# Reordered steps of a three-layer transformer kernel: query blocks before transposes, seven of eight head pairs projected early, key weights by converting transfers

## The diff under test

The first layer's key weights come by converting transfers from POOL, as the value weights do, and ACT's `wk_scale` goes; the factor 10 / (2 pi) that it applied is put into the first normalisation (`ln`, `root`), and taken back out of the values by scaled gate vectors. SyncE issues the next rows' loads ahead of the weight transfers that stood before them. In step 6, four query blocks precede the first pair of transposes instead of two following them, and the second half of `vv_out` moves from step 7 to step 6; ACT's `stat1`, `qk_out` and `turned1` are reordered to match. After the last attention product, four blocks of the last output projection are summed over seven pairs of heads ahead of the wait for the eighth, in banks that `wob_bank` gives.

```diff
...
@@ -305,6 +304,12 @@
         def ring(u):
             return RING[:, (u % 3) * 8192:(u % 3) * 8192 + 8192]
+
+        def wob_bank(r):
+
+            if 2 <= r < 6:
+                return PS2[(r - 2) // 2][:, (r % 2) * 512:(r % 2) * 512 + 512]
+            return PE2[r % 2]
         WSRC = {"wo": woa_s, "ff": wsg_s, "vv": wvb_s, "q": wq_s, "k": wkb_s, "wob": wob_s,
                 "out": wsg_s}
@@ -375,13 +380,7 @@
             for t in range(4):
                 load_x(0, t)
             s.dma_start(out=IDENTB[:], in_=identb_d).then_inc(d_id, 16)
-            for h in range(4):
-                if h > 0:
-                    s.wait_ge(d_wv[h - 1], 16)
-                s.dma_start(
-                    out=WSTAGE.rearrange("p (g c) -> p g c", c=1024)[:, :, h * 256:h * 256 + 256],
-                    in_=wk_d.rearrange("(g p) c -> p g c", p=128)[:, :, h * 256:h * 256 + 256]
-                ).then_inc(d_wk[h], 16)
+            s.wait_ge(d_wv[2], 16)
             for t in range(4):
                 load_x(1, t)
             s.dma_start(out=BVO[:], in_=bv_d).then_inc(d_bv, 16)
@@ -413,14 +412,14 @@
                     s.wait_ge(v_ff, j * 8 + 2 * t + 2)
                     s.dma_start(out=x2_s[j * 512 + t * 128:j * 512 + t * 128 + 128, :],
                                 in_=xt(j, t)).then_inc(d_x2[t], 16)
-                if k == 1:
-                    keep_w(3)
-                load_w(5 * k - 1)
                 if j < 2:
                     for t in range(4):
                         s.wait_ge(v_ap[2], j * 4 + t + 1)
                         s.wait_ge(d_x2[t], j * 16 + 16)
                         load_x(j + 2, t)
+                if k == 1:
+                    keep_w(3)
+                load_w(5 * k - 1)
                 for t in range(4):
                     if t == 2:
                         if k == 3:
@@ -515,8 +514,14 @@
                 g.wait_ge(a_sq, n_sq1(k, t) + 2 if n == 0 else (n_sq2, n_sq3)[n - 1](k, t) + 1)
                 chained(g.tensor_tensor(t0, s1[:, :, 0], s1[:, :, 1], ALU.add))
                 chained(g.tensor_scalar(m, t0, 1.0 / D, None, ALU.mult))
-                chained(g.tensor_tensor(t0, m, m, ALU.mult))
-                chained(g.tensor_scalar(t1, S2[:, o:o + 2], 1.0 / D, 1e-5, ALU.mult, ALU.add))
+                if n == 0:
+                    chained(g.tensor_scalar(t0, t0, TPI / PH / D, None, ALU.mult))
+                    chained(g.tensor_tensor(t0, t0, t0, ALU.mult))
+                    c2 = (TPI / PH) ** 2
+                else:
+                    chained(g.tensor_tensor(t0, m, m, ALU.mult))
+                    c2 = 1.0
+                chained(g.tensor_scalar(t1, S2[:, o:o + 2], c2 / D, c2 * 1e-5, ALU.mult, ALU.add))
                 chained(g.tensor_tensor(t1, t1, t0, ALU.subtract))
                 g.tensor_tensor(r, t1, NHALF[:], ALU.pow).then_inc(p_ln[n], 1)
                 g.wait_ge(p_ln[n], (k - (n == 0)) * 2 + i + 1)
@@ -525,8 +530,12 @@
                 i = q % 4
                 g.wait_ge(v_mv, q + 1)
-                chained(g.tensor_scalar(RS4[:, i:i + 1], MV4[:, 2 * i + 1:2 * i + 2], 1e-5,
-                                        None, ALU.add))
+                if q < 4:
+                    chained(g.tensor_scalar(RS4[:, i:i + 1], MV4[:, 2 * i + 1:2 * i + 2], 1e-5,
+                                            (TPI / PH) ** 2, ALU.add, ALU.mult))
+                else:
+                    chained(g.tensor_scalar(RS4[:, i:i + 1], MV4[:, 2 * i + 1:2 * i + 2], 1e-5,
+                                            None, ALU.add))
                 g.tensor_tensor(RS4[:, i:i + 1], RS4[:, i:i + 1], NHALF[:, 0:1], ALU.pow
                                 ).then_inc(p_r4, 1)
@@ -550,20 +559,22 @@
                 g.memset(VST[:, i * 1536:i * 1536 + 1536].rearrange(
                     "p (n c) -> p n c", c=192)[:, :, 64:128], 1.0).then_inc(p_one, 1)
-            def cast_wv(h):
-                g.dma_start(
-                    out=WV.rearrange("p (g c) -> p g c", c=1024)[:, :, h * 256:h * 256 + 256],
-                    in_=wv_d.rearrange("(g p) c -> p g c", p=128)[:, :, h * 256:h * 256 + 256]
-                ).then_inc(d_wv[h], 16)
+            def cast_kv(h):
+
+                for w, w_d, d_w in ((WK, wk_d, d_wk), (WV, wv_d, d_wv)):
+                    g.dma_start(
+                        out=w.rearrange("p (g c) -> p g c", c=1024)[:, :, h * 256:h * 256 + 256],
+                        in_=w_d.rearrange("(g p) c -> p g c", p=128)[:, :, h * 256:h * 256 + 256]
+                    ).then_inc(d_w[h], 16)
             g.wait_ge(d_x[0], 16)
-            cast_wv(0)
+            cast_kv(0)
             for t in range(4):
                 root(t)
             for h in range(1, 4):
                 g.wait_ge(d_wv[h - 1], 16)
-                cast_wv(h)
-            g.wait_ge(a_wk, 4)
+                cast_kv(h)
+            g.wait_ge(d_wv[3], 16)
             cast_w(ring(0), woa_d, d_rc[0])
             cast_w(ring(1), wts_d, d_rc[1])
             g.wait_ge(a_rot, 9)
@@ -663,7 +674,7 @@
                 if s == 0:
                     t_.wait_ge(a_tr, n_tr1(k, 3) + 1)
                 if k == 0 and s % 2 == 0:
-                    t_.wait_ge(a_wk, s // 2 + 1)
+                    t_.wait_ge(d_wk[s // 2], 16)
                 if k * 8 + s > 0:
                     t_.wait_ge(v_fr, k * 8 + s)
                 wide8(PKV[:, 0:512], WK, s * 128, XN1[k % 2]).then_inc(t_kr, 1)
@@ -805,21 +816,16 @@
                             vv(j, 2)
                             vv(j, 3)
                     if s == 6:
+                        for b in range(4 if k > 0 else 0):
+                            qk("q", j, b)
                         if k < NCH - 1:
                             turn_pair(0, k + 1, 0)
-                        if k > 0:
-                            qk("q", j, 0)
-                            qk("q", j, 1)
                     elif s == 7:
-                        if k > 0:
-                            qk("q", j, 2)
-                            qk("q", j, 3)
-                        if k < NCH - 1:
-                            turn_pair(0, k + 1, 2)
                         if k > 0:
                             qk("q", j, 4)
                             qk("q", j, 5)
                         if k < NCH - 1:
+                            turn_pair(0, k + 1, 2)
                             kr(k + 1, 0)
                             vp(k + 1, 0)
                         if k == 0:
@@ -933,7 +939,26 @@
                 if g > 0:
                     av(2 * g - 2)
                     av(2 * g - 1)
-            for n in range(2 * NE - 40, 2 * NE):
+
+            def last_wob(r, part):
+
+                ins = rows8(wob_bank(r), OT2[1], r // 2, ring(ring_of("wob", 0)), r % 2, part)
+                if part[-1] == 7:
+                    ins.then_inc(t_e, 1)
+
+            t_.wait_ge(v_nm, 62)
+            for r in range(4):
+                if r < 2:
+                    t_.wait_ge(v_e, NE - 21 + r)
+                last_wob(r, range(7))
+            t_.wait_ge(v_nm, 64)
+            for r in range(4):
+                last_wob(r, range(7, 8))
+            for r in range(4, 8):
+                if r >= 6:
+                    t_.wait_ge(v_e, NE - 25 + r)
+                last_wob(r, range(8))
+            for n in range(2 * NE - 24, 2 * NE):
                 half_piece(n)
@@ -943,6 +968,8 @@
             v.memset(CNT[:, 1:2], 1.5707963267948966).then_inc(v_ini, 1)
             v.wait_ge(d_c, 32)
             v.tensor_single_scalar(FB[:], VECS[:, 32:40], 1.0 / TPI, ALU.mult).then_inc(v_fb, 1)
+            v.tensor_single_scalar(VECS[:, 16:32], VECS[:, 16:32], TPI / PH, ALU.mult
+                                   ).then_inc(v_ini, 1)
             v.wait_ge(v_fb, 1)
             v.tensor_single_scalar(R512[:, 0:8], FB[:], 512.0, ALU.mult).then_inc(v_r5, 1)
             v.wait_ge(v_r5, 1)
@@ -1126,9 +1153,9 @@
                         if s in (4, 5):
                             ff_res(j, 2 * s - 8)
                             ff_res(j, 2 * s - 7)
-                        elif s in (6, 7):
-                            vv_out(j, 2 * s - 12)
-                            vv_out(j, 2 * s - 11)
+                        elif s == 6:
+                            vv_out(j, 0)
+                            vv_out(j, 1)
                     if k < NCH - 1 and s == 7:
                         apply(0, k + 1, 2)
                         apply(0, k + 1, 3)
@@ -1144,6 +1171,9 @@
                         elif s in (4, 5):
                             apply(2, j, 2 * s - 8)
                             apply(2, j, 2 * s - 7)
+                        elif s == 6:
+                            vv_out(j, 2)
+                            vv_out(j, 3)
                     if k < NCH - 1 and s == 6:
                         apply(0, k + 1, 0)
                         apply(0, k + 1, 1)
@@ -1187,7 +1217,7 @@
             def piece(m):
                 kind, t, h = e_kind(m)
```

(42 more changed lines are left out.)

## The computation

```python
x = x + attn_a(layernorm(x), Wk, Wv, Wo, gate, freqs)   # phasor memory, below
x = x + layernorm(x) @ sign(weight).T
x = x + attn_b(layernorm(x), Wq, bq, Wk, bk, Wv, bv, Wo, bo)  # causal, 16 heads of 64
x = x + layernorm(x) @ sign(weight).T

def attn_a(x, Wk, Wv, Wo, gate, freqs):
    k = exp(1j * 10 * (x @ Wk)); v = x @ Wv          # 16 heads of 64
    rotors = exp(1j * t * freqs)
    pos   = real(cumsum(v * rotors) * conj(rotors)) / sqrt(t)
    assoc = real(cumsum(v * conj(k shifted by one row)) * k) / sqrt(t)
    return (pos * gate[:, 0] + assoc * gate[:, 1]) @ Wo
```

## The kernel as it stood

| | us |
|---|---|
| Time before, median of 3 (range) | 968.01 (967.78 to 975.81) |
| Time of the profiled execution | 968.65 |
| Span of its slowest core (others from 961.3) | 967.1 |
| PE busy | 806.1 (83%) |
| DVE busy | 618.6 (64%) |
| ACT busy | 600.8 (62%) |
| POOL busy | 197.7 (20%) |

### Profiler output for the unedited kernel

One profiled execution on the slowest core, in us unless ns is written; L12 is line 12 of the kernel. 1 busy time (PEld: TensorE's weight loads), 2 busy tenths in 40 slices (PEclk: granted clock), 3 DMA queues, 4 the chain that ended last, 5 costly groups with the idle time before them and its releaser, 6 DMA issues.

```text
span 967.1 us, 14598 instructions; the slowest of 8 cores (961.3 to 967.1 us)
## 1 busy us (share of the span) xinstructions
PE 806.1 (83%) x4128; PEld 344.4 (36%) x4128; DVE 618.6 (64%) x986; ACT 600.8 (62%) x841; POOL 197.7 (20%) x345
## 2 busy tenths in 40 slices
PE   1755687759998799987978789988889999999976
PEld 1311333324443344433424334433333333333333
DVE  5698969967798767988418854466334532563255
ACT  3788357565475644753245566676888888888810
POOL 2002111212011220111014311153033122430010
PEclk9978798988999989999989999999999999999989
DMA  8849607788582759617789214320121012100102
GB/s 214 216 81 206 102 1 150 253 240 153 149 237 99 235 150 184 209 74 202 239 234 306 72 44 153 110 104 6 55 93 56 12 44 88 44 2 23 64 2 87
DMA packets 43005, 120.80 MB, mean 125 GB/s; under 512 B 3504, under 2 KB 22960, under 8 KB 39728
## 3 DMA queue, kind: packets, MB, share of 16 engines
q1 hardware_dynamic: 32528, 105.19, 34.0%
q0 software_dynamic: 10400, 14.68, 10.9%
HBM read 97.32 MB, written 39.32 MB: 141 GB/s over the span
## 4 chain that ended last, share of the span: by engine, by line
PE 53%; DVE 17%; issue 12%; ACT 9%; DMA 5%; POOL 2%; DVEq 1%; SPq 0%; ACTq 0%; POOLq 0%
PE PTR L649 12%; PE PJB L876 10%; PE PKV L642 6%; PE PJA L642 4%; PE PJA L649 4%; PE PKV L853 3%; ACT XNS L1466 3%; PE PJB L649 3%; PE PTR L642 3%; DVE R L991 3%; PE PJB L642 3%; PE PJA L853 3%; DMA X<-x 3%; DMA q_s<-R 2%; DVE X L1168 2%
## 5 line engine op out<-in xcount | busy, mean ns | idle before, releaser
L1466 ACT ACTIVATE XNS<-PKV 128x1024 bf16<-128x1024 f32 x128 | 131.3, 1026 | 55.1 <-PE PKV L853 54.9
L876 PE MATMUL PJB<-XNS,R 128*128 128x512 bf16 (+3 forms) x640 | 144.3, 348 | 17.5 <-DVE X L1168 17.4
L642 PE MATMUL PKV<-R 128*128 128x512 bf16 x512 | 127.6, 405 | 12.6 <-DVE R L969 5.7
L605 POOL TENSOR_SCALAR_AFFINE_SELECT XNS<-XNS 128x256 bf16<-128x256 bf16 x128 | 54.3, 430 | 284.2 <-ACT XNS L1466 221.2
L1466 ACT ACTIVATE XNS<-PJA 128x1024 bf16<-128x1024 f32 x96 | 98.4, 1025 | 0.1
L649 PE MATMUL PTR<-RING,XNS 128*128 128x512 bf16 x384 | 95.2, 383 | 3.8 <-DVE XNS L1200 2.2
L876 PEld LDWEIGHTS PJB<-XNS,R 128*128 128x128 bf16 x640 | 59.8, 98 | 85.8 <-issue 30.1
L657 PE MATMUL PTR<-IDENTB,LNB 128*128 128x128 bf16 x512 | 44.4, 237 | 46.3 <-DVE LNB L1054 25.8
L642 PEld LDWEIGHTS PKV<-R 128*128 128x128 bf16 x512 | 52.1, 103 | 83.6 <-issue 32.1
L853 PE MATMUL PJA<-R 64*128 64x512 bf16 (+2 forms) x320 | 55.1, 337 | 14.5 <-ACT XNS L1466 12.6
L649 PE MATMUL PJA<-RING,XNS 128*128 128x512 bf16 x192 | 49.8, 419 | 20.1 <-DVE X L1072 13.3
(11 more groups left out here) (131 smaller groups left out, 1376.4 us busy)
## 6 DMA issues: line engine op xcount, KB each, us to landing
X<-x SPq DMA_DIRECT2D x16, 512.0 KB, 10.4
RING<-wsg_s SPq DMA_DIRECT2D x4, 2048.0 KB, 13.2
x_s<-X SPq DMA_DIRECT2D x12, 512.0 KB, 3.1
RING<-woa_s SPq DMA_DIRECT2D x3, 2048.0 KB, 14.8
RING<-wvb_s SPq DMA_DIRECT2D x3, 2048.0 KB, 12.5
RING<-wq_s SPq DMA_DIRECT2D x3, 2048.0 KB, 11.3
RING<-wkb_s SPq DMA_DIRECT2D x3, 2048.0 KB, 8.9
RING<-x_s SPq DMA_DIRECT2D x12, 512.0 KB, 3.3
```

The costliest lines, as they stand in the source:

```text
L605: g.affine_select(pb, pb, [[0, 2], [1, 128]], ALU.is_ge, 0.0, base=0, channel_multiplier=-1).then_inc(p_sel, 1)
L642: ins = t_.matmul(out, w[:, i * 1024 + c0:i * 1024 + c0 + 128], src[:, i * 512:i * 512 + 512], start=(i == 0), stop=(i == 7))
L876: ins = t_.matmul(PO2[h][:, q0:512], VS[kt // 4][:, va + h * 64:va + h * 64 + 128], pb[:, h * 512:h * 512 + nq], start=(i == 0), stop=(i = ...
L1466: s_.activation(pb, ps[:], AF.Exp, scale=0.125).then_inc(a_exp, 1)
```

## Measured

The edit cost 0.51% of the run time.

The changed kernel takes 973.42 us (median of 20 runs) where the kernel before takes 968.23 us beside it: a ratio of 1.0051, with a 95% interval from 1.0031 to 1.0071. It is slower by half a per cent. The profiled execution took 977.85 us, with a span of 976.3 us on its slowest core; it is among the longest of the undisturbed runs of this kernel, 968.5 to 978.5 us, so that its trace shows more loss than the median does.

A forecast was written before the change was run, and what follows sets the result against it. It held that no single engine bounds the kernel where the change acts; gains of 4.5 + 3 + 3.5 + 2.5 + 2 = 15.5 us gave 952.5 us, 8 times in 10 between 943 and 963.

The forecast's parts named there:

- the end of chunk 1: After chunk 1, PE waits 7.99 us for the transposes' input; earlier row loads and query blocks were to gain 3 us.
- the end of chunk 2: After chunk 2, a 2.02 us wait ends in eleven products of 0.44 us instead of 0.22; gain of 3.5 us.
- the start: Kernel start: four conversions of 1.90 us leave ACT, but DVE's work limits the same steps; 4.5 of 7.6 us gained.
- the tail: After the last attention product: 28 early products fill PE's 4.72 us wait, then DVE sets the pace; gain of 2 us.
- The way to the other side: Value drain waits for its store, late statistics cost some 5 us at two chunk ends, slow tail clock: about 969 us.
- Filling PE's waits with query blocks: At chunk ends: blocks fill PE's wait only once the values' second half is drained, which waits for stores; no separate size.
- The end of chunk 3: After chunk 3, where PE has a 4.50 us wait: a gain of 2.5 us.

## Looking back

### Why the prediction was wrong

It forecast 952.5 us, 1.6% faster, and the kernel became 0.5% slower. The main cause is that two moves meet at the chunk ends: the drain of the second half of the values, and the query blocks behind it, were moved ahead in DVE's and PE's order, to a point only 7.6 us after the issue of a store whose buffer the drain needs, and at the same time 4 MB of weight transfers were moved to just ahead of that store in SyncE's queue. The drain waits 12.10 us for it at the end of chunk 1 and 4.99 us at the end of chunk 2 on the slowest core, and all that DVE has behind it waits too. Either move alone does no such harm: with the loads put back the kernel took 0.9946 (0.9927 to 0.9965) of the time before, with the query blocks and drains put back 0.9928 (0.9869 to 0.9987), with both put back 0.9938 (0.9909 to 0.9966), and with both in place 1.0051 (1.0031 to 1.0071). By these ratios the start and the tail gain about 6 us of the 6.5 forecast, the three chunk ends, forecast to gain 9, gain nothing clear of the noise with either move alone, and the two together cost about 11 us more; 0.5, 9 and 11 us make up the distance from 952.5 us to 973.

**The start, predicted 4.5 us: right, a little large.** Without ACT's four conversions the first output projection begins at 111.54 instead of 115.38 us, 3.84 us earlier (3.06 on the mean of the cores), and the key product that had waited 2.59 us for a conversion waits 0.87 us for DVE. The weights came in time.

**The end of chunk 1, predicted a gain of 3 us: the step that failed.** The prediction saw that the drain would wait for stores in a crowded queue, and booked that as a smaller gain. The wait was not sized, and it turns the gain into a loss: from the first output projection of chunk 0 to that of chunk 1 the slowest core took 134.93 us instead of 125.43. The store landed 19.57 us after its issue, with 4 MB of weights issued 4 us ahead of it. The Trainium skill, page "DMA: Bandwidth & Descriptors", section "Queues, rings and completion order", says that the transfers that SyncE issues run on one row of rings, one ring on each DMA engine, and that each DMA engine takes up the descriptors of a ring in order. The traces agree: with the order of issue on SyncE alone put back, so that the weights are issued 14 us ahead of the store, it landed 11.3 to 13.2 us after its issue by core where it had taken 13.8 to 20.6, and the drain's wait fell from 6.3 to 13.1 us to 3.9 to 5.7 us. The prediction read what the earlier row loads free (the statistics begin at 200.07 instead of 207.58, 7.5 us earlier, of which the start gave 3.8) and not what the transfers that they overtake would now delay.

**The end of chunk 2, predicted a gain of 3.5 us: wrong sign.** The same wait took 4.99 us on the slowest core, and PE stood idle 6.92 us where it had waited 3.29 and 2.02; the stretch lost 4.50 us there, 1.75 on the mean of the cores, whose waits were 0.2 to 5.0 us.

**The way to the other side was named, and its price was near in part by luck.** It gave 969 us for a value drain that waits for its store and late statistics, some 5 us at each of two chunk ends, and a slow clock in the tail. The wait and the late statistics are in the trace; but the loss was 9.50 and 4.50 us on the slowest core, the tail kept its gain, and that reckoning left out the weights that now stand next to the store. It should have been a likely case: its condition could be read from the trace before. There the first value store was issued at 201.78 and took 12.8 us to land, at 214.6, and the drain moved from 219.78 to about 209.4, where the sums of step 6 end; that is a wait of some 5 us with the loads as they were, and with the loads put back 3.9 to 5.7 us were measured.

**Filling PE's waits with query blocks was worth nothing even with the weights away from the store.** With the loads put back, moving the blocks does not show against not moving them (0.9946 and 0.9938, within both intervals). In the traces of these two, on the mean of the cores, the moved blocks gain 1.7 us at the end of chunk 2 and lose 2.0 us at the end of chunk 1. There the drain still waits for its store, and DVE then waits 7.91 us on the slowest core for the scale of the second pair of rows that it normalises, because ACT's statistics for it now stand behind query drains, and those behind the blocks; how the 2.0 us divide between the two waits was not separated. In the changed kernel ACT's order may be a part of the loss: with all statistics ahead of the query drains, and a wait for the store still of 6.6 to 12.8 us, the kernel took 1.0021 (0.9968 to 1.0073) of the time before, some 3 us less than the changed kernel, with an interval that reaches from nothing to 8 us.

**The end of chunk 3, predicted 2.5 us:** the wait of 4.50 us for the drain became 1.82 us, but the stretch to the first score took 0.91 us more on the slowest core (0.74 less on the mean of the cores). PE waits 2.49 us more at the fifth query block for a query drain, which waits 7.78 us for a store (3.29 in the kernel before); how the rest divides was not settled.

**The tail, predicted 2 us: right, and for the reasons given.** These were that products summed early fill PE's wait of 4.72 us, that DVE's adds then set the pace, and that PE idles behind them and slows again. From the end of the last normalised pair to that of the last add it takes 36.15 us instead of 37.80. The last row's adds come 3.6 us earlier after that pair, and the sixteen products after them, behind a wait of 4.59 us, take 5.46 us instead of 3.61, which takes back 1.85 us.

**Stores put ahead of the weights moved the wait on.** With the weights issued behind the first two value stores the drain waited for nothing, and the first two chunk ends got 12 us back on the slowest cores; but the kernel still took 1.0065 (1.0015 to 1.0116). The stores of query blocks then lay behind the weights: a query drain on ACT waited 9.01 us for one at the end of chunk 1 and 14.40 us in chunk 3, and PE waited 11.53 and 9.11 us for what stood behind those drains. So what costs time is the place of the weights among stores that are waited for soon, not one store.

### What to carry to other kernels

When a load is moved ahead of a bulk transfer, list what is issued next on that queue and who waits for it: the bulk is not gone, it now stands ahead of the next small store. When a consumer is moved ahead in an engine's order, look up when the transfer that frees its buffer lands, in the trace before, since everything behind it on that engine waits as well. Two moves at one seam are to be timed apart before they are timed together: here neither did harm alone, and the second on top of the first cost 10 to 12 us.

### What was not expected of the hardware

A store of 384 KB took 19.57 us from issue to landing with 4 MB issued 4 us ahead of it on the same queue, and 12.3 us with the same 4 MB issued 14 us ahead, while the shortest landing of such a store in the changed kernel was 2.8 us. And cores that run one program waited 6.3 to 13.1 us for the same store. Together with such waits at the other chunk ends their spans spread over 16.5 us instead of 5.8; the store's wait at the end of chunk 1 is not all of that, since with the loads put back, and waits of 3.9 to 5.7 us there, they still spread over 13.8 us. The time is that of the slowest core, so a wait that differs by core costs more than its mean: the mean span grew by 5.4 us, the slowest by 9.2.
